# Softmax denominators from sums over two query-key steps, added up in place on GpSimd

## The diff under test

The steps of a query tile are put together into sets. For even c the diagonal step stands alone and the others go in pairs; for odd c all go in pairs, the diagonal step in the first. That makes 20 sets of 36 steps: 4 of one step and 16 of two. For a set of two, GpSimd adds two tiles of exponentials into a slot of `sums`, then the third and the fourth onto the slot in place, each add behind the one before it by a semaphore. TensorE computes denominators only at the last step of a set. A diagonal step's second key tile has only its upper 128 queries; in a set of two that goes into the last add, which is then half as wide. ScalarE now waits for the set's sum as well before it writes over a slot of exponentials.

```diff
+def sum_sets():
+    sets = []
+    for c in range(QH):
+        if c % 2 == 0:
+            sets.append((FIRST_OF[c],))
+        rest = range(FIRST_OF[c] + 1 - c % 2, LAST_OF[c] + 1)
+        sets += [(k, k + 1) for k in rest[::2]]
+    return sets
...
-            def pair_sum(g, s):
-                c, i = STEPS[s]
-                n, lo = g * NS + s, P if i == c else 0
-                pool.wait_ge(exp_done, 2 * n + 2)
-                if n >= SUM_SLOTS:
-                    pool.wait_ge(batch_done, n - SUM_SLOTS + 1)
-                a, b = (probs[:, n % SLOTS, k, :, lo:QW] for k in range(2))
-                nc.gpsimd.tensor_tensor(sums[:, n % SUM_SLOTS, :, lo:QW], a, b, ALU.add).then_inc(sum_done, 1)
+            step = Steps(pool, sum_step, 0)      # do(): then_inc, and the engine waits for it
...
+            def set_sum(g, j):
+                q = g * len(SETS) + j
+                at = sums[:, q % SUM_SLOTS]
+                diagonal = [s for s in SETS[j] if STEPS[s][0] == STEPS[s][1]]
+                wide = [(s, k) for s in SETS[j] for k in range(2) if k == 0 or s not in diagonal]
+                if q >= SUM_SLOTS:
+                    g_old, j_old = divmod(q - SUM_SLOTS, len(SETS))
+                    pool.wait_ge(batch_done, g_old * NS + SETS[j_old][-1] + 1)
+                if len(wide) == 1:
+                    exp_waited(g, diagonal[0], 1)
+                    nc.gpsimd.tensor_tensor(at[:, :, P:QW], probs_of(g, diagonal[0], 0, P),
+                                            probs_of(g, diagonal[0], 1, P), ALU.add).then_inc(sum_done, 1)
+                    return
+                exp_waited(g, *wide[1])
+                step.do(nc.gpsimd.tensor_tensor(at, probs_of(g, *wide[0], 0), probs_of(g, *wide[1], 0), ALU.add))
+                exp_waited(g, *wide[2])
+                step.do(nc.gpsimd.tensor_tensor(at, at, probs_of(g, *wide[2], 0), ALU.add))
+                if diagonal:
+                    lo, last = P, (diagonal[0], 1)
+                else:
+                    lo, last = 0, wide[3]
+                exp_waited(g, *last)
+                nc.gpsimd.tensor_tensor(at[:, :, lo:QW], at[:, :, lo:QW], probs_of(g, *last, lo), ALU.add
+                                        ).then_inc(sum_done, 1)
...
                 if half == 0 and n >= SLOTS:
+                    g_old, s_old = divmod(n - SLOTS, NS)
                     act.wait_ge(batch_done, n - SLOTS + 1)
+                    act.wait_ge(sum_done, g_old * len(SETS) + SET_OF[s_old] + 1)
...
-                n, lo = g * NS + s, P if i == c else 0
-                pe.wait_ge(sum_done, n + 1)
+                n, j = g * NS + s, SET_OF[s]
+                q = g * len(SETS) + j
+                lo = P if SETS[j] == (s,) else 0
+                pe.wait_ge(sum_done, q + 1)
...
+            def products(g, s):
+                mm = values(g, s)
+                if s == SETS[SET_OF[s]][-1]:
+                    mm = denominators(g, s)
                 mm.then_inc(batch_done, 1)
```

More of the change, by code:

```diff
@@ L434 @@
 LAG = 3
+def sum_sets():
[6 more added lines that the diff above has]
+    return sets
+SETS = sum_sets()
+SET_OF = [j for j, steps in enumerate(SETS) for s in steps]
 LEAD, FIRST_LEAD = 18, 12
@@ L499, in part_b @@
         st_ready, exp_done = sem("st_ready"), sem("exp_done")
-        sum_done, batch_done = sem("sum_done"), sem("batch_done")
+        sum_step, sum_done, batch_done = sem("sum_step"), sem("sum_done"), sem("batch_done")
         od_copied = sem("od_copied")
@@ new lines, in probs_of, with exp_waited @@
+            def probs_of(g, s, k, lo):
+                return probs[:, (g * NS + s) % SLOTS, k, :, lo:QW]
+            def exp_waited(g, s, k):
+                pool.wait_ge(exp_done, 2 * (g * NS + s) + k + 1)
+            def set_sum(g, j):
[22 more added lines that the diff above has]
+                                        ).then_inc(sum_done, 1)
@@ L634, in _ @@
             for g in range(GROUPS):
-                for s in range(NS):
-                    pair_sum(g, s)
+                for j in range(len(SETS)):
+                    set_sum(g, j)
         @block.scalar
@@ L779, in values @@
                     for h in range(GROUP):
-                        nc.tensor.matmul(od_ps[h * HD:(h + 1) * HD, 0, lo:QW], vs[:, 2 * i + k, :],
-                                         probs[:, n % SLOTS, k, h, lo:QW], start=s in FIRST_OF and k == 0, stop=False)
+                        mm = nc.tensor.matmul(od_ps[h * HD:(h + 1) * HD, 0, lo:QW], vs[:, 2 * i + k, :],
+                                              probs[:, n % SLOTS, k, h, lo:QW], start=s in FIRST_OF and k == 0,
+                                              stop=False)
+                return mm
             def denominators(g, s):
                 c, i = STEPS[s]
-                n, lo = g * NS + s, P if i == c else 0
-                pe.wait_ge(sum_done, n + 1)
+                n, j = g * NS + s, SET_OF[s]
+                q = g * len(SETS) + j
+                lo = P if SETS[j] == (s,) else 0
+                pe.wait_ge(sum_done, q + 1)
                 if lo:
@@ L793, in denominators @@
                     mm = nc.tensor.matmul(od_ps[h * HD:(h + 1) * HD, 1, lo:QW], ones[:],
-                                          sums[:, n % SUM_SLOTS, h, lo:QW], start=False, stop=s in LAST_OF)
+                                          sums[:, q % SUM_SLOTS, h, lo:QW], start=False, stop=s in LAST_OF)
+                return mm
+            def products(g, s):
+                mm = values(g, s)
+                if s == SETS[SET_OF[s]][-1]:
+                    mm = denominators(g, s)
                 mm.then_inc(batch_done, 1)
@@ L798, in batch @@
                 if s >= 0:
-                    values(g, s)
-                    denominators(g, s)
+                    products(g, s)
                 elif g > 0:
-                    values(g - 1, s + NS)
-                    denominators(g - 1, s + NS)
+                    products(g - 1, s + NS)
             def group(g, first, last):
```

## What the kernel has to compute

```python
q, k = apply_rope(q), apply_rope(k)              # 4 query heads share a key head
scores = q @ k.T / sqrt(32), with keys after the query masked out
attn = softmax(scores, axis=-1) @ v              # exp(s - max) @ v / sum(exp(s - max))
```

## The kernel as it stood

| What the page shows | Value |
|---|---|
| profiled execution | 3745.81 us, span 3744.0 us |
| TensorE (PE) busy | 3527.0 us, 94% |
| TensorE weight load (PEld) busy | 2456.8 us, 66% |
| VectorE (DVE) busy | 2269.7 us, 61% |
| GpSimd (POOL) busy | 1638.5 us, 44%; its pair sums (L632) 1229.5 us |
| ScalarE (ACT) busy | 1413.4 us, 38% |
| denominators from sums, L793 on PE | 326.9 us, 4608 instructions |

### Its profile

The page is one execution under the profiler, slowest core; times in us unless marked ns, Lnnn a source line. Parts: engine busy times, 40 slices in busy tenths (PEclk is TensorE's granted clock), DMA queues, the critical chain, the costliest instruction groups (busy, mean ns, idle before and its releaser), DMA issues. The chain is left out here.

```text
span 3744.0 us, 68112 instructions
## 1 busy us (share of the span) xinstructions
PE 3527.0 (94%) x27648; PEld 2456.8 (66%) x27648; DVE 2269.7 (61%) x3912; ACT 1413.4 (38%) x1660; POOL 1638.5 (44%) x781
## 2 busy tenths in 40 slices
PE   2988888889999999999999999999999689999999
PEld 1777777756666666666666666666665278888887
DVE  3656666577676677667667666766764434444443
ACT  2222222225555555555555555555556211000000
POOL 5322222025555555555655555565566122222222
PEclk9999999979999999999999999999999799999999
DMA  9877777331221122122122112112210533434432
GB/s 247 208 195 194 191 189 191 98 79 29 59 53 36 46 56 49 35 61 51 31 55 53 46 36 57 48 37 60 51 38 15 192 71 92 98 92 91 92 95 62
DMA packets 249970, 325.82 MB, mean 87 GB/s; under 512 B 64090, under 2 KB 157914, under 8 KB 249730
## 3 DMA queue, kind: packets, MB, share of 16 engines
q1 hardware_dynamic: 231298, 255.29, 26.0%
q0 software_dynamic: 18432, 67.12, 8.1%
HBM read 223.74 MB, written 97.52 MB: 86 GB/s over the span
## 5 line engine op out<-in xcount | busy, mean ns | idle before, releaser
L678 DVE TENSOR_REDUCE mpart<-mx_ps 128x1 f32<-128x512 f32 (+3 forms) x2560 | 1432.4, 605 | 615.0 <-PE mx_ps L731 384.3
L632 POOL TENSOR_TENSOR sums<-probs 128x1024 f32<-128x1024 f32 (+1 forms) x576 | 1229.5, 2135 | 926.5 <-ACT probs L647 913.8
L647 ACT ACTIVATE probs<-st_ps 128x1024 f32<-128x1024 f32 (+1 forms) x1152 | 1063.3, 973 | 950.4 <-PE st_ps L762 687.6
L728 PE MATMUL mx_ps<-k_max,qs 96*128 96x512 f32 (+3 forms) x2560 | 907.0, 416 | 18.0 <-POOL masks L623 15.0
L762 PE MATMUL st_ps<-qs,k_score 98*128 98x512 f32 (+1 forms) x2304 | 718.8, 407 | 0.0
L728 PEld LDWEIGHTS mx_ps<-k_max,qs 96*128 96x128 f32 x2560 | 466.9, 195 | 294.8 <-DVE mpart L678 176.3
L780 PE MATMUL od_ps<-probs,vs 128*32 128x256 f32 (+1 forms) x9216 | 589.4, 373 | 0.0
L762 PEld LDWEIGHTS st_ps<-qs,k_score 98*128 98x128 f32 x2304 | 420.0, 193 | 71.1 <-issue 12.1
L780 PEld LDWEIGHTS od_ps<-probs,vs 128*32 128x32 f32 x9216 | 240.7, 109 | 226.4 <-issue 111.5
L203 POOL DMA_INDIRECT hbuf<-in_tok_table,idx x128 | 195.8, 1530 | 351.7 <-ACT xn L234 232.0
L986 POOL TENSOR_TENSOR h<-h,bb 128x1024 f32<-128x1024 f32 x32 | 105.1, 3285 | 542.1 <-DVE xn_c L1084 542.1
(11 more groups left out here) (102 smaller groups left out, 3793.6 us busy)
## 6 DMA issues: line engine op xcount, KB each, us to landing
qs<-q_hi_scratch SPq DMA_DIRECT2D x128, 256.0 KB, 4.6
h_scratch<-hbuf SPq DMA_DIRECT2D x32, 512.0 KB, 3.5
q_hi_scratch<-rot_hi SPq DMA_DIRECT2D x64, 256.0 KB
q_lo_scratch<-rot_lo SPq DMA_DIRECT2D x64, 256.0 KB
qs<-q_lo_scratch SPq DMA_DIRECT2D x64, 256.0 KB, 5.7
o_scratch<-od_sb SPq DMA_DIRECT2D x128, 128.0 KB
o_in<-o_scratch SPq DMA_DIRECT2D x32, 512.0 KB, 4.5
o_in<-recip_scratch SPq DMA_DIRECT2D x128, 128.0 KB, 7.9
```

The costliest lines, as they stand in the source:

```text
L632: nc.gpsimd.tensor_tensor(sums[:, n % SUM_SLOTS, :, lo:QW], a, b, ALU.add).then_inc(sum_done, 1)
L647: nc.scalar.activation(probs[:, n % SLOTS, half, :, lo:QW], st_ps[:, half, :, lo:QW], ACT.Exp, scale=float(HD) ** -0.5).then_inc(exp_done, 1)
L678: nc.vector.tensor_reduce(mpart[:, h * TPC + t, kc:kc + 1], mx_ps[:, e % MAX_BANKS, 0:w], AX, ALU.max).then_inc(max_done, 1)
L728: mm = nc.tensor.matmul(out, qs[c][0:K_ROWS, h, t * P:(t + 1) * P], k_max[0:K_ROWS, kc * CT:kc * CT + w], start=True, stop=not diagonal)
```

## Timing with the edit

Run time went down by 2.3%.

The changed kernel takes 3661.14 us, the median of 4 runs (3659.59 to 3663.12), against 3748.27 us before in the same session: 87 us less, a ratio of 0.9768 with a 95% interval of 0.9751 to 0.9785. The prediction was 3660 us.

A forecast was written before the change was run, and what follows sets the result against it. TensorE was taken to set the pace in the attention stage: 7.0 us saved a group, 112 us in 16 groups, of which four fifths, 90 us, were counted, giving 3660 us with a range of 3630 to 3712 us.

The forecast's parts named there:

- The main cause: Attention stage: TensorE sets the pace; each full denominator block taken from it saves 0.44 us, 7.0 us a group.
- GpSimd keeps up: Attention groups: GpSimd's wide and half-wide adds need 115 us a group, against about 126 us that TensorE then needs.
- The rival by which the kernel would get slower: GpSimd's dependent in-place adds cost 0.5 us more each: 141 us a group, about 3875 us; slower by over 0.2%: 0.09.
- VectorE's banks: Attention steps: VectorE's wide reductions fill 3.1 of about 3.5 us, so some saving turns into waits for free banks.
- the counted 112 us: Denominator blocks taken from TensorE: 15.8 us a group before, 8.8 after; 7.0 us a group, 112 us in 16 groups.
- the 15 steps that it looked at: Steps of the last two query tiles, 55.5 us before the change; TensorE saves 3.1 us there.
- its tightest part: Last two query tiles: TensorE needs 52.4 us, GpSimd 50.2 plus perhaps 2 us of waits, which is level.
- the three steps of delay: Between scores and denominators: three steps, about 10 us, absorb a GpSimd backlog that the light diagonal steps work off.

## Looking back

### Why the prediction was right, and which step of it was wrong

**The main cause, as forecast.** The forecast was that TensorE sets the pace and that each full block of denominators taken from it saves 0.44 us, 7.0 us a group. A middle group went from 133.04 to 126.17 us, 6.87 us, and 14 of them gave 96.2 us. When 16 full blocks a group with weights of zero, the same work as the blocks taken away, were put back on TensorE, with GpSimd's sets as changed, a middle group took 132.88 us and the kernel 3762.05 us. So the gain is TensorE's time, at 0.42 us a block. It is not the smaller number of points at which TensorE waits for a sum.

**GpSimd keeps up, as forecast.** The forecast set 115 us of adds a group, and a few us for waits between them, against 126 us of TensorE. The adds kept their 2.38 us in place, and one that depends on the add before it starts 2.46 us after it (1649.55 and 1652.01 us in the changed kernel), so the step over the semaphore takes 0.08 us. Leaving two of three adds out of every set of two moved a middle group from 126.17 to 126.14 us. The Trainium skill's "GPSIMD Engine Reference", section 3.1, puts an add of two inputs at about 2.6 cycles an element and reckons with 1.2 GHz; worked out from that page, 1024 elements are 2.2 us by estimate before dispatch, and the measured 2.38 us lies a little above it.

**The rival by which the kernel would get slower had a wrong sum.** The prediction took 0.5 us more for each dependent add and made 26 us a group of it, which charges all 52 adds. Only 32 of them depend on another. By the same price that is 16 us, so GpSimd would need 131 us a group, 2 us under the 133 us of before: by the same reckoning the kernel would still be some 30 us faster, not slower. The extra cost of 0.5 us did not happen either.

**VectorE's banks: the step that was wrong.** The prediction took a fifth, some 22 us, off the counted 112 us because the saving would turn into waits for VectorE to free the banks of the maxima. The middle groups kept 6.87 of the 7.0 us, so at most 0.2 us a group was lost. The prediction had reckoned 4.6 reductions a step, all at the 684 ns of a wide one, 3.1 us of a step of 3.5. In the 15 steps that it looked at (1682.90 to 1738.43 us of the kernel before) only 51 of 70 are wide:

```profile
L678 DVE TENSOR_REDUCE mpart<-mx_ps 128x1 f32<-128x512 f32 x51 | 32.2, 683 | 8.9 <-PE mx_ps L728 6.9 <-PE mx_ps L731 1.6
L678 DVE TENSOR_REDUCE mpart<-mx_ps 128x1 f32<-128x256 f32 x7 | 2.8, 422 | 2.6 <-PE mx_ps L731 2.6
L678 DVE TENSOR_REDUCE mpart<-mx_ps 128x1 f32<-128x128 f32 x8 | 2.2, 289 | 2.7 <-PE mx_ps L731 2.7
L678 DVE TENSOR_REDUCE mpart<-mx_ps 128x1 f32<-128x384 f32 x4 | 2.0, 553 | 1.5 <-PE mx_ps L731 1.5
```

They take 39.2 us in all, 2.6 us a step, which leaves VectorE 0.9 us a step. Its idle time before the wide reductions fell from 293.7 us in 1557 to 227.6 us in 1552, so it took the faster pace out of its own idle time.

**Why the total came out all the same.** That is luck: another loss of like size stood where the 22 us had been. Between the two profiled executions 82.9 us of the counted 112 were gained. Of the missing 29 us, 23.4 lie in the last group, 3.9 in the first and 1.8 in the 14 between.

**What stood in its place: the last group.** The prediction reckoned 16 average groups, and took its tightest part where maxima are computed as well. From the sixth query tile of the last group on, there are none left for a later group. TensorE's step was 2.56 us there before, 5.1 us for two, and GpSimd needs 7.22 us for a set of two. The backlog that the three steps of delay can absorb ran out, TensorE's products waited 15.1 us for sums, and these 21 steps went from 49.86 to 68.83 us. With sets of one step there alone they took 49.90 us and the kernel 3640.82 us, 20 us less. That shows the pace of GpSimd as the cause of this loss.

**A small loss in the first group.** It gained 3.08 instead of 6.87 us. The granted clock averaged 0.66 instead of 1.00 from 800 to 810 us, and 0.83 instead of 1.00 from 850 to 860 us. At 799.4 us both kernels stood at the same product within 0.13 us; the first copy then came 2.26 us later than before, and from there to the end of the group 5.34 us were gained instead of 6.87. In both stretches products of one shape took longer in the changed kernel, so the clock is the likely cause. For the second stretch the kernel with the 16 blocks put back bears it out: its clock was 1.00 from 850 to 860 us, and from the first copy to the end of the group it took 141.06 us against the changed kernel's 135.89, 5.17 us more where a middle group takes 6.71 more. So the same 1.5 us is missing in the changed kernel by this comparison too. No run was made to test it, and what tips the clock is open.

### What to carry to other kernels

Moving work from the engine that sets the pace to one with idle time paid all but in full here (6.87 of 7.0 us a group) as long as the second engine's time for the same steps stayed under the first's: count both for a step of each kind, not for the average. The steps without the filler work (the maxima, here), at the end of a software pipeline, are where the helper became the limit; there the old split is the better one (20 us of this kernel). And when a saving comes out below its count, look for the stretch in which it is missing before naming a wait: here 14 of 16 groups had 98% of it. A busy time is summed from the rows of every shape: the price of the widest one, taken for all, had VectorE nearly full where it had a quarter of its time free.

### What the runs showed of the hardware that was not expected

Work on TensorE can be free beside a slower helper: of the blocks with weights of zero that were put back, the ten in the last 21 steps of the last group cost nothing. The stretch took 68.05 us with them (2864.06 to 2932.11) and 68.83 us without, and in both the adds on GpSimd were the same.

TensorE's granted clock, at its two levels of 1.2 and 2.4 GHz, fell in the last group of the changed kernel where TensorE had waited (PE, PEld, DVE, ACT and POOL busy, then the clock, 1.00 for 2.4 GHz and 0.50 for 1.2 GHz, DMA share and GB/s):

```profile
2767.00:2781.00 14.00, 11.63 (x118) 5.51 (x118) 0.00 (x0) 9.05 (x10) 13.69 (x6) 1.00 0.00 0
2782.00:2785.00 3.00, 3.00 (x20) 1.70 (x20) 0.00 (x0) 2.34 (x3) 2.92 (x3) 0.50 0.15 51
2786.00:2798.00 12.00, 10.23 (x102) 5.09 (x102) 0.00 (x0) 7.33 (x8) 11.77 (x6) 1.00 0.01 1
2799.00:2802.00 3.00, 3.00 (x20) 1.60 (x12) 0.00 (x0) 1.49 (x3) 2.84 (x3) 0.50 0.01 3
```

The weights of the denominators had waited 2.64 us for a sum up to 2781.32 us, and 2.25 us up to 2797.00. Not every wait was followed by a fall: after one of 1.56 us, at 2810.36, the clock stayed at 1.00 to 2817 us.

In the first group it fell as well, with no wait of that size ahead: the longest of TensorE's waits from 795 to 803 us was 0.8 us, and from 846 to 858 us 0.4 us, in both kernels. The kernel before, at the first and the fifth query tile (timeline of TensorE):

```profile
802.48 0.63 PE L762 MATMUL st_ps<-qs,k_score 98*128 98x512 f32 x2
...
855.97 1.07 PE L780 MATMUL od_ps<-probs,vs 128*32 128x256 f32 x16
```

and the same products in the changed kernel:

```profile
802.87 1.05 PE L805 MATMUL st_ps<-qs,k_score 98*128 98x512 f32 x2
...
856.52 1.91 PE L823 MATMUL od_ps<-probs,vs 128*32 128x256 f32 x16
```

The products take 0.4 and 0.8 us longer there, and both kernels had come to them in the same way, with five or six products of the maxima made at VectorE's pace. TensorE is shown as busy for 9.56 us from 850 to 860 us in both, so its busy time does not tell a slower clock from a full engine. The clock's column does: 1.00 before and 0.83 in the changed kernel.
